# Text value weight and tokens loaded ahead, all key tiles and five value tiles in the first part of a cross-attention kernel

**Profiler page.** The page is one execution under the profiler, slowest core; times in us unless marked ns, Lnnn a source line. Parts: engine busy times, 40 slices in busy tenths (PEclk is TensorE's granted clock), DMA queues, the critical chain, the costliest instruction groups (busy, mean ns, idle before and its releaser), DMA issues.

```text
span 232.0 us, 5088 instructions; the slowest of 8 cores (226.0 to 232.0 us)
## 1 busy us (share of the span) xinstructions
PE 195.3 (84%) x1887; PEld 152.0 (66%) x1887; DVE 154.1 (66%) x279; ACT 114.3 (49%) x279; POOL 117.2 (51%) x174
## 2 busy tenths in 40 slices
PE   0296999975987788598899799999899989998984
PEld 0195799964966386385676586786686857565554
DVE  2789454268047755355968767998798758688742
ACT  2032542251127549646874964876834947341220
POOL 2035655444507616577465677457741643465542
PEclk9999799999599979979999999999999999999999
DMA  5999885889946925946939456637532150514212
GB/s 122 264 301 291 273 202 166 171 230 212 251 137 161 283 65 141 239 84 175 208 86 236 118 162 175 140 113 196 124 99 83 30 173 11 166 25 150 88 61 113
DMA packets 33617, 36.68 MB, mean 158 GB/s; under 512 B 4156, under 2 KB 30484, under 8 KB 33592
## 3 DMA queue, kind: packets, MB, share of 16 engines
q1 hardware_dynamic: 32207, 34.93, 57.6%
q10 hardware_dynamic: 1385, 1.41, 1.8%
HBM read 15.87 MB, written 3.85 MB: 85 GB/s over the span
## 4 chain that ended last, share of the span: by engine, by line
PE 54%; DVE 13%; DMA 10%; SPq 10%; issue 5%; ACT 4%; POOL 2%; ACTq 0%; POOLq 0%; DVEq 0%
PE r_ps L746 7%; PE a_ps L635 6%; DMA q_stack<-q_part 6%; PE t_ps L695 5%; PE r_ps L674 5%; PE t_ps L682 5%; DVE m_sb L998 4%; PE b_ps L662 4%; SPq L511 4%; SPq L499 4%; PE q_ps L612 3%; DMA wk_land<-in_wk 3%; PE a_ps L746 2%; PE q_ps L616 2%; PE q_ps L710 2%
## 5 line engine op out<-in xcount | busy, mean ns | idle before, releaser
L998 DVE TENSOR_REDUCE m_sb<-a_ps 128x8 f32<-128x616 f32 x80 | 46.2, 619 | 28.4 <-PE a_ps L635 28.2
L1012 DVE TENSOR_TENSOR p_sb<-r_ps,p_sb 120x512 f32<-120x512 f32 x80 | 52.3, 682 | 13.2 <-PE r_ps L674 12.8
L860 ACT ACTIVATE p_sb<-b_ps 120x512 f32<-120x512 f32 x80 | 44.7, 598 | 8.3 <-PE b_ps L662 7.7
L635 PE MATMUL a_ps<-k_stack,q_stack 96*128 96x120 bf16 x320 | 24.5, 221 | 9.6 <-DVE m_sb L1001 6.0
L674 PE MATMUL r_ps<-inv_stack,bcast_sb 96*120 96x256 bf16 x160 | 30.6, 281 | 2.2 <-DVE p_sb L1012 1.9
L662 PE MATMUL b_ps<-q_stack,k_stack 108*120 108x256 bf16 x160 | 28.5, 280 | 4.0 <-ACT p_sb L860 3.2
L1113 POOL TENSOR_TENSOR q_rest<-q_rest,q_part 128x256 f32<-128x256 f32 x24 | 17.4, 724 | 24.0 <-ACT q_rest L836 24.0
L635 PEld LDWEIGHTS a_ps<-k_stack,q_stack 96*128 96x128 bf16 x320 | 18.6, 100 | 15.6 <-DVE m_sb L1001 9.2
L674 PEld LDWEIGHTS r_ps<-inv_stack,bcast_sb 96*120 96x120 bf16 x160 | 17.1, 132 | 11.2 <-issue 5.4
L662 PEld LDWEIGHTS b_ps<-q_stack,k_stack 108*120 108x120 bf16 x160 | 17.8, 134 | 9.3 <-ACT p_sb L860 7.8
L612 PE MATMUL q_ps<-x_hi,wq_hi 128*128 128x256 f32 x66 | 19.8, 327 | 3.8 <-DVE wq_lo L1054 1.9
(11 more groups left out here) (142 smaller groups left out, 389.7 us busy)
## 6 DMA issues: line engine op xcount, KB each, us to landing
q_stack<-q_part SPq DMA_DIRECT2D x48, 192.0 KB, 3.7
k_stack<-k_blk SPq DMA_DIRECT2D x46, 90.0 KB, 2.7
x_sb<-in_x_t SPq DMA_DIRECT2D x8, 384.0 KB, 4.6
xres<-in_x SPq DMA_DIRECT2D x8, 320.0 KB, 3.4
out<-xres SPq DMA_DIRECT2D x8, 320.0 KB, 2.6
inv_stack<-inv_part SPq DMA_DIRECT2D x24, 64.0 KB, 2.2
q_stack<-m_t SPq DMA_DIRECT2D x24, 48.0 KB
v_rows<-v_raw ACTq DMA_DIRECT2D x6, 160.0 KB, 2.7
```

The costliest lines, as they stand in the source:

```text
L635: last = nc.tensor.matmul(a_ps[:, bank, j * NKEY:(j + 1) * NKEY], q_stack[0:NROW, i, at, half * P:(half + 1) * P], k_stack[0:NROW, i, at, ...
L860: nc.scalar.activation(p_sb[:, b % PB, 2 * u:2 * u + 2, :], score_bank(PAIRS * b + u), ACT.Exp, scale=SCALE).then_inc(exp_done, 1)
L998: nc.vector.tensor_reduce(dst(first, first + 1), src[:, :, :, at:at + n], AX.X, ALU.max)
L1012: nc.vector.tensor_tensor(both, norm_bank(PAIRS * b + u), both, ALU.mult).then_inc(p_done, 1)
```

**Old kernel.**

| what | value |
|---|---|
| median of 3 runs | 232.85 us (232.27 to 233.76) |
| profiled execution, its time | 233.95 us |
| its span, slowest of 8 cores | 232.0 us |
| matrix engine (PE) busy | 195.3 us, 84% |
| vector engine (DVE) busy | 154.1 us, 66% |
| scalar engine (ACT) busy | 114.3 us, 49% |
| GpSimd (POOL) busy | 117.2 us, 51% |
| chain that ended last, by engine | PE 54%, DVE 13%, DMA 10%, issuing queue 10% |

**Computes.**

```python
# x (64, 256, 320), context (64, 120, 512); 20 heads of 16
q = heads(x @ to_q_w)
out = 0
for name, tokens in (("", ctx[:, :77]), ("object", ctx[:, 77:81]), ("others", ctx[:, 81:85]), ("ip", ctx[:, 85:])):
    k, v = heads(tokens @ to_k_w[name]), heads(tokens @ to_v_w[name])
    out += merge(softmax(q @ k.T / 4) @ v)
result = out @ to_out_w + to_out_b + x
```

**Change tried.** The text value weight and the second half of the text tokens are loaded ahead of the image tokens, image key weight, queries' input and query weight. All ten key tiles and the first five value tiles now stand in the first part, in a new order. The scalar engine makes the high parts of six of the loads, which the vector engine made before. The image value weight's split moves from step 356 to -125 of the walk, ahead of the first maxima at 287. The stacks of keys of all batches wait for all ten key tiles. The query bank of the third projection of batch 0 is another one, the query stack is three tensors, and the query weight lands in other memory. Most tables of the walk have new numbers. The arithmetic is the same.

```diff
 
 
 SMALLS = -1
-KTILES = [(c, 0, HALF, 0) for c in range(NC)] + [(c, 0, B, 3) for c in range(NC)] + [(0, 0, B, SMALLS)] + [(c, HALF, HALF, 0) for c in range(NC)]
+KTILES = [(c, b0, HALF, 0) for b0 in (0, HALF) for c in range(NC)] + [(c, 0, B, 3) for c in range(NC)] + [(0, 0, B, SMALLS)]
 NKT = len(KTILES)
 KT_SMALL = KTILES.index((0, 0, B, SMALLS))
-KFIRST = KT_SMALL + 1
-
-KBANK = (0, 1, 2, 3, 0, 1, 2, 3, 2, 3)
+
+KBANK = (0, 1, 2, 3, 0, 1, 2, 3, 0, 1)
 
 
...
 
 
 TOK_A, TOK_A2, TOK_B, WK_TXT, WK_TXT2, WQ, TOK_IP, WK_IP, WK_OBJ, WK_OTH, WV_IP, WV_TXT, WV_OBJ, WV_OTH, WO = range(15)
-SPLITS = (WK_TXT, TOK_A, WK_TXT2, TOK_A2, TOK_IP, WK_IP, WQ, TOK_B, WV_TXT, WV_IP, WO)
-LATE_SPLITS = SPLITS[9:]
+SPLITS = (WK_TXT, TOK_A, WK_TXT2, TOK_A2, WV_TXT, TOK_B, TOK_IP, WK_IP, WQ, WV_IP, WO)
+LATE_SPLITS = SPLITS[-2:]
+ACT_SPLITS = (WK_TXT, TOK_A, WK_TXT2, TOK_A2, TOK_B, TOK_IP)
+DVE_SPLITS = (WV_TXT, WK_IP, WQ, WV_IP, WO)
 
 
...
-LOADS = (-314, 69, 195, 433, 522, 542, 868, 1110)
-QUERIES = (157, 248, 417, 582, 788, 961, 1128, 1313)
-KEYS = (206, 278, 324, 617, 787, 1020, 1112, 1347)
-MAXIMUMS = (226, 404, 569, 765, 951, 1125, 1276, 1480)
-SOFTMAX = (478, 648, 847, 1020, 1199, 1371, 1553, 1730)
+LOADS = (-319, 91, 120, 388, 563, 594, 898, 1101)
+QUERIES = (-9, 281, 444, 613, 800, 983, 1154, 1330)
+KEYS = (253, 318, 339, 595, 876, 1016, 1206, 1326)
+MAXIMUMS = (287, 423, 602, 787, 967, 1132, 1297, 1500)
+SOFTMAX = (500, 684, 846, 1027, 1210, 1396, 1555, 1746)
...
-VALUE_LOAD = 314
-WO_LOAD = -1217
-SPLIT_AT = (356, 531)
-K_AT = (-1335, -87, 2)
-KEY_HIGH = (-1352, -259, 296)
-V_AT = (-993, -177, -103, -21, 312, 331, 371, 376, 530)
-BEGIN, END = -1834, 3156
+VALUE_LOAD = 415
+WO_LOAD = -951
+SPLIT_AT = (-125, 687)
+VEARLY = 5
+V_AT = (337, 341, 393, 567)
+BEGIN, END = -971, 3058
...
         x_lo = sb("x_lo", [P, NC - 1, S], F32R)
         q_part = sb("q_part", [P, PARTS, NC, S], BF16)
         q_rest = sb("q_rest", [P, NC, S], F32)
-        q_stack = sb("q_stack", [NROW + SHIFT, R, SLOTS, S], BF16)
+        q_stack = [sb(f"q_stack{i}", [NROW + SHIFT, SLOTS, S], BF16) for i in range(R - 1)]
+
+        with nc.sbuf_tensor("wq_land", [P, NC, C], F32) as wq_land:
+            pass
+        q_stack.append(sb(f"q_stack{R - 1}", [NROW + SHIFT, SLOTS, S], BF16))
         k_blk = sb("k_blk", [P, PARTS, B, NC, NKEY], BF16)
         k_stack = sb("k_stack", [NROW + SHIFT, R, SLOTS, NKEY], BF16)
         m_sb = sb("m_sb", [P, R, 2, NC, NSEG, 8], F32)
...
             oth_land = esb("oth_land", [P, KC, C], F32)
             small_tok = esb("small_tok", [P, KC, 2 * SMALL], F32)
 
-            with nc.sbuf_tensor("wq_land", [P, NC, C], F32) as wq_land:
-                pass
             v_raw = esb("v_raw", [P, NV, C], F32)
 
...
 
             eng.wait_ge(raw_in[item], 16)
 
+        def high_ready(eng, item):
+
+            if item in ACT_SPLITS:
+                eng.wait_ge(act_high, ACT_SPLITS.index(item) + 1)
+            else:
+                eng.wait_ge(dve_high, DVE_SPLITS.index(item) + 1)
+
         def v_stores(i, v):
 
             return sum(32 if VTILES[t][0] == SMALLS else 16 for t in range(i, v, NV))
...
 
         def q_bank(b, c):
 
-            return (q_ps, t_ps, r_ps[:, 0, :, :].rearrange("p a q -> p (a q)"))[c] if b == 0 else q_ps
+            return t_ps if b == 0 and c == 1 else q_ps
 
         def run(early, step):
 
...
             def load_raw(item):
                 sp.dma_start(raw_view(item), sources[item].rearrange("(k p) n -> p k n", p=P)).then_inc(raw_in[item], 16)
 
+            def load_small():
+                sp.dma_start(small_tok[:, :, :], source["ctx_small"].rearrange("(k p) n -> p k n", p=P)).then_inc(small_in, 16)
+
+            def load_order():
+                sp.dma_start(small_order[:, :], source["small_order"]).then_inc(small_in, 16)
+
+            def load_constants():
+                for name, dst in (("ident", ident), ("e_den", den_sb), ("e_bcast", bcast_sb), ("wo_rows", halves)):
+                    sp.dma_start(dst[:], source[name]).then_inc(consts_in, 16)
+
+            def load_image_values():
+                sp.wait_ge(raw_low, split_number(WK_IP))
+                load_raw(WV_IP)
+
+            def load_shifts():
+                for i in range(R):
+                    sp.dma_start(k_stack[NROW:, i, :, :], k_shift).then_inc(shift_in, 16)
+
             def early():
-                for item in (WK_TXT, TOK_A, WK_TXT2, TOK_A2, TOK_IP, WK_IP):
-                    load_raw(item)
+                load_raw(WK_TXT)
+                load_raw(TOK_A)
+                load_raw(WK_TXT2)
+                load_raw(TOK_A2)
+                load_raw(WV_TXT)
+                load_raw(TOK_B)
+                load_raw(TOK_IP)
+                load_raw(WK_IP)
                 load_x(0)
                 load_raw(WQ)
-                sp.dma_start(small_tok[:, :, :], source["ctx_small"].rearrange("(k p) n -> p k n", p=P)).then_inc(small_in, 16)
-                sp.dma_start(small_order[:, :], source["small_order"]).then_inc(small_in, 16)
-                for item in (WK_OBJ, WK_OTH, TOK_B, WV_TXT):
-                    load_raw(item)
-                for name, dst in (("ident", ident), ("e_den", den_sb), ("e_bcast", bcast_sb), ("wo_rows", halves)):
-                    sp.dma_start(dst[:], source[name]).then_inc(consts_in, 16)
+                load_small()
+                load_order()
+                load_raw(WK_OBJ)
+                load_raw(WK_OTH)
+                load_constants()
                 load_x(1)
-                sp.wait_ge(raw_low, split_number(WK_IP))
-                load_raw(WV_IP)
-                for part in range(PARTS):
-                    stack_queries(0, part)
+                load_image_values()
+                stack_queries(0, 0)
+                stack_queries(0, 1)
+                stack_queries(0, 2)
                 first_keys()
-                for i in range(R):
-                    sp.dma_start(k_stack[NROW:, i, :, :], k_shift).then_inc(shift_in, 16)
+                load_shifts()
+
 
             def load_value_weights():
 
...
             def first_keys():
 
                 for row, part_done in ((0, k_hi), (3, k_hi), (1, k_mid), (2, k_lo)):
-                    sp.wait_ge(part_done, KFIRST)
+                    sp.wait_ge(part_done, NKT)
                     sp.dma_start(k_stack[row:NROW:len(KPART), 0, :, :], k_blk[:, KPART[row], 0, :, :]).then_inc(k_in[0], 16)
 
             def next_x(b, _):
...
-                sp.wait_ge(k_lo, KFIRST if b < HALF else NKT)
+                sp.wait_ge(k_lo, NKT)
                 for row in KEY_ROWS[half]:
                     sp.dma_start(k_stack[row:NROW:len(KPART), i, :, :], k_blk[:, KPART[row], b, :, :]).then_inc(k_in[i], 16)
...
                 for times, step in steps:
                     for b, x in due(times, now):
                         step(b, x)
-                for v in once(V_AT, now):
+                for v in late_values(V_AT, now):
                     v_tile(v)
-                for x in once(K_AT, now):
-                    k_tile(KFIRST + x)
 
             def product(out, left, right, done, item, first=None):
 
                 terms = ((0, 0), (0, 1), (1, 0))
                 for at, (x, y) in enumerate(terms):
                     if at == 0:
-                        pe.wait_ge(raw_high, split_number(item if first is None else first))
+                        high_ready(pe, item if first is None else first)
                     if at == 1:
                         pe.wait_ge(raw_low, split_number(item))
                     for k in range(KC):
                         if at == 0 and k == KC // 2 and first is not None:
-                            pe.wait_ge(raw_high, split_number(item))
+                            high_ready(pe, item)
                         last = nc.tensor.matmul(out, left[x](k), right[y](k),
                                                 start=(k == 0 and at == 0), stop=(k == KC - 1 and at == len(terms) - 1))
                 last.then_inc(done, 1)
...
                                                     start=(k == 0), stop=(k == KC - 1), tile_position=(0, row), skip_group_check=True)
                     last.then_inc(v_proj, 1)
                     return
-                if v == 0:
-                    pe.wait_ge(q_hi, NC)
                 weight = (wv_hi, wv_lo) if s == 0 else (wip_hi, wip_lo)
                 src = (txt_hi, txt_lo) if s == 0 else (ip_hi, ip_lo)
                 product(out[0:n, 0:C], [lambda k, x=x: x[:, k, at:at + n] for x in src],
...
 
             def early():
                 pe.wait_ge(cleared, CLEARS - 1)
-                for t in range(NC + 1):
-                    k_tile(t)
-                for c in range(NC):
-                    project_q(0, c)
+                k_tile(0)
+                k_tile(1)
+                k_tile(2)
+                v_tile(0)
+                v_tile(1)
+                k_tile(3)
+                k_tile(4)
+                k_tile(5)
```

(239 more changed lines are left out.)

**After the run.** New time over old: 1.0355, so slower.

The changed kernel takes 242.33 us (median of 4 runs, 239.9 to 242.61) against 233.31 us for the kernel before (4 runs). The ratio is 1.0355, with a 95% interval of 1.0305 to 1.0405: slower by 9 us.

The account below looks back on a forecast made before the run. Loads, then the chain to the first softmax, bound the start; the matrix engine bounds middle and end. Even, minus 1, 2.2 and 1.5 gives -4.7 us, partly lost again: -3 us, likeliest 229.8 us, range 225.5 to 235.5.

Parts of the forecast that it names:

- The delay of the first maxima: Start of batch 0: waiting for all ten key tiles before the key stacks makes the first maxima about 2.5 us later.
- The filler: Wait before the first maxima: a fifth value tile (1.8 us) and a next-batch query projection fill it, making this part about even.
- The hole between 20 and 25 us: Matrix engine, busy 3.11 of 5 us awaiting the query weight's split: text values and keys fill it, perhaps 1 us gained.
- The image value products: From 55 to 60 us, behind the image value weight's late split: 2.2 us idle time and 1.5 us slow multiplications saved.
- The walk: Order of the pieces behind the first part: no term of its own in the sum, apart from the earlier image value split.
- The other side that was named: Before first maxima: matrix engine idle 3 to 4 us, pipeline 3 us late, 236 us; slower by over 1% given 0.24.

**Why the prediction was wrong.**

**The main cause.** Batch 0's first scores for maxima (in short, the first maxima) start 5.9 us later, at 50.4 instead of 44.5 us (medians over the eight cores), because work on text values was put ahead of what they need: image tokens, image key weight, x and query weight, and the stacks made of them. With the order of the later pieces, the walk, as before, the changed first part took 239.72 us, 2.5% above the kernel before, with the first maxima 5.0 us late and the end of the median core 5.6 us late. In three more kernels with the old walk the first maxima were 2.6, 5.1 and 7.3 us late and the end 3.1, 5.4 and 8.1 us: a late start is carried to the end.

Two things were seen to make the start late, and they do not add. The loads: with those of the text value weight (640 KB) and of the second half of the text tokens (616 KB) put ahead in the old kernel, and nothing else changed, the time was 238.52 us (2.4% more) and the first maxima came at 49.6 us. The image tokens landed at 17.4 us there, at 12.5 us before. The products: with the same changed order of loads and the old walk, but the five value tiles behind the last key tile (and the parts of batch 1's x made early), the changed first part cost 0.9% instead of 2.5% (235.97 us, first maxima at 47.2 us). In the changed kernel itself the matrix engine never waited between 10 and 33 us, so there its products, and the splits beside them, stood directly ahead of the queries. How the delay is shared between loads, splits and products in the changed kernel is not shown.

The rest of the loss belongs to the new order of the walk: with the old first part it cost 1.4% (237.11 us). The mean granted clock of the eight cores was 0.67 there from 90 to 100 us and 0.77 from 110 to 120 us, against 0.86 and 0.98 before; that this is the whole of the loss is not shown.

**The delay of the first maxima, put at 2.5 us.** This is the step that failed. The split of the last key tile was forecast to end near 44.5 us and ended at 44.9 us, and the first key stack was issued at 43.4 us. But I added the landing and stopped at 48 us, where the first scores began at 51.1 us, 5.7 us later than before. The landing of the stacks took longer than counted: with the next batch's query projection made earlier, out of the way, the engine still stood still for 4.4 us before the first maxima (49.3 us, the kernel took 244.34 us). And the projection stood between, starting at 49.22 us after 4.87 us of idle time, at a lowered clock (0.60 from 50 to 55 us).

**The filler, put down as making this part even.** I counted a fifth value tile and a projection as work done in the wait for the stacks. In fact seven products had left that wait. Before, three later key tiles and four value tiles stood between the small keys' tile and the first maxima, from 33.02 to 45.36 us, and they hid the issue and landing of the stacks. After, one value tile stood behind the last key tile, and the engine was idle for 4.87 us. With the value tiles back behind the last key tile the kernel took 239.64 instead of 244.34 us. That move also took three products from ahead of the queries, so it does not price the filler alone.

**The hole between 20 and 25 us, put at 1 us gained.** It was filled: 5.00 us busy of 5 instead of 3.11. It did not bring the first maxima forward: the queries started 10.5 us later, and the idle time came back ahead of the maxima. By 50 us the engine had been busy 34.3 us (0.85 + 9.99 + 10.00 + 8.33 + 5.13), against 37.1 us before (0.85 + 8.88 + 8.11 + 10.00 + 9.22).

**The image value products, put at 2.2 and 1.5 us gained.** The wait for the late split is gone, and the products ran at full pace: two tiles, 24 multiplications, in 3.6 us from 56.33 to 59.94 us. The mechanism was right, and a gain of this size is seen: the first maxima were 5.9 us late at batch 0 and 2.1 us late at batch 1, and with the old first part and the new walk 2.2 us late and 1.0 us early. Whether the split alone made it is not shown. It did not last: in the changed kernel the delay was 6.0 us again at batch 4 and 8.5 us at batch 7.

**The walk, put at nothing.** Of the new tables the prediction priced only the early split, and gave no reason for leaving out the rest. Together, with that gain in it, they cost 1.4% by themselves; the first maxima fell behind between batch 3 and the end. Which table does it was not tried.

**The other side that was named** was near: an idle matrix engine before the first maxima and a pipeline that starts late. It was priced at 3 us and 236 us; the engine stood idle for 4.87 us, the start was 5.9 us late, and with the walk the result was 242.33 us.

**What to carry to other kernels.**

A start that is bound by loads is ordered by what its longest latency chain needs (here split, projection, parts, stacks by DMA), even if the matrix engine has a hole ahead of it; work that nothing waits for soon belongs behind that chain, where it hides the landing of the stacks, and in an amount that fits. With eight products there, three of them late key tiles, the stacks were issued by 42.2 us but the first maxima waited for the products until 51.8 us, and the kernel took 241 to 243 us. Ask of every hole that is filled whether the filler was already filling another one. Retimed tables of a pipeline are a change of their own, and are priced or measured apart. And follow a delay over several batches: here a gain at batch 1 was lost again by batch 4, which the total alone does not show.

**What the runs showed of the hardware.**

Idle time of the matrix engine cost more than itself. In the kernel before with only the two loads moved, the engine was busy 2.25 us of 5 between 20 and 25 us, and the next five microseconds ran at clock 0.50. The eight multiplications of the first query projection took 1.87 us there (27.10 to 28.97 us), and 1.27 us in the kernel before (22.50 to 23.77 us). Over the whole change the engine was busy 5.1 us longer for the same 1,887 multiplications, beside 9 us of time lost.
